# A graph layer's scatters one group further behind their gathers, and the next stage's first message gather ahead of the wait for them

### What is the reference?

```python
def _egnn_conv(x, src, dst, edge_attr, W_msg, W_edge, W_root, b):
    msg = x[src] @ W_msg + edge_attr @ W_edge
    agg = jax.ops.segment_max(msg, dst, num_segments=x.shape[0])
    agg = jnp.where(jnp.isneginf(agg), 0.0, agg)
    return agg + x @ W_root + b
c1 = leaky_relu(_egnn_conv(x, src, dst, edge_attr, W1_msg, W1_edge, W1_root, b1))
c2 = leaky_relu(_egnn_conv(c1, src, dst, edge_attr, W2_msg, W2_edge, W2_root, b2))
x = layernorm(x + c2)
# attention over the same edges: q from src nodes, k and v from dst nodes
scores = clip(einsum("ehd,ehd->eh", q, k), -10.0, 10.0)
w = exp(scores) / (segment_sum(exp(scores), src)[src] + 1e-8)
out = layernorm(x + x + segment_sum(w[:, :, None] * v, src))
# 50000 nodes, 25000 edges sorted by dst, 96 features, 32 edge features, 4 heads, float32
```

### What was edited?

Layer 2's puts run three groups behind their fetch (`BEHIND = 3`) where they ran two. `m12` and the two rings of semaphores of its puts and stores get four buffers each in place of three. The store of layer 2's rows to `m2_table`, issued by SyncE, still follows two groups behind. Attention's message buffer `m2_got` is moved to the end of the arena, past everything that layer 2 uses, and the first message fetch of attention is issued after the wait for the stores to `m2_table` but ahead of the wait for the puts; in attention's loop group 0 then has its destination fetch alone.

```diff
--- before.py
+++ after.py
@@ -47,6 +47,7 @@
     NODE = 3 * D
     RAW_NODES = 3
     LAG = 2
+    BEHIND = 3
     SET = 4 * TG
     CH = TILES // 2
     CW = P + 2
@@ -158,17 +159,17 @@
         carve = carver(rest, ARENA - first_free)
         m1_got = carve(3, TG, D)
         c1T = carve(2, GE)
-        m12 = carve(3, TG, 2 * D)
         matched = carve(TG, GE, dt=BF16)
-
-
-        carve = carver(arena, ARENA)
+        m12 = carve(BEHIND + 1, TG, 2 * D)
+        in_use = first_free + 3 * TG * D + 2 * GE + TG * GE // 2 + (BEHIND + 1) * TG * 2 * D
+
+
+        carve = carver(arena, ARENA - 2 * TG * D)
         raw_nodes = [carve(TG, NODE) for _ in range(RAW_NODES)]
         raw_ends = [carve(TG, NODE) for _ in range(2)]
         unit_xT = carve(2, GE)
         unit_c1T = carve(2, GE)
         dst_pre = carve(TG, D)
-        m2_got = carve(2, TG, D)
         endsT = carve(2, GE)
         q_sb = carve(TG, D)
         same = carve(SAME)
@@ -186,6 +187,8 @@
         rstd = carve(2, SET)
         shift = carve(2, 2 * TG)
         both_rstd = carve(2, TG)
+        m2_got = arena[:, ARENA - 2 * TG * D:ARENA].rearrange("p (a b c) -> p a b c", b=TG, c=D)
+        assert in_use <= ARENA - 2 * TG * D
 
 
         carve = carver(arena, ARENA)
@@ -289,8 +292,8 @@
         c_max_done = sem("c_max_done")
         c_back_done = sem("c_back_done")
         c_rows_made = sem("c_rows_made")
-        c_stored = ring("c_stored", 3)
-        c_put = ring("c_put", 3)
+        c_stored = ring("c_stored", BEHIND + 1)
+        c_put = ring("c_put", BEHIND + 1)
         c_counted = sem("c_counted")
 
         x_copied = sem("x_copied")
@@ -456,7 +459,7 @@
                 b = g - 2
                 if b >= 0:
                     wait(sp, c_rows_made, b + 1)
-                    sp.dma_start(edge_rows(m2_table, b), m12[:, b % 3, :, D:2 * D]).then_inc(c_stored[b % 3], 16)
+                    sp.dma_start(edge_rows(m2_table, b), m12[:, b % (BEHIND + 1), :, D:2 * D]).then_inc(c_stored[b % (BEHIND + 1)], 16)
 
             wait_all(sp, c_put, PUT)
             wait_all(sp, c_stored, 16)
@@ -541,13 +544,13 @@
             pool.wait_ge(a_stored, 16 * G)
             pool.wait_ge(ends_zeroed, 32)
             pool.wait_ge(ptr_made, 1)
-            for g in range(G + 2):
+            for g in range(G + BEHIND):
                 if g < G:
                     wait(pool, c_root_done, g - 2)
                     for j in range(TG):
                         t = g * TG + j
                         fetch(m1_got[:, g % 3, j, :], m1_table, ptr[:, t:t + 1], c_got[g % 3])
-                b = g - 2
+                b = g - BEHIND
                 if b == 0:
                     pool.wait_ge(puts_made, 1)
                     pool.wait_ge(agg_zeroed, 16 * G)
@@ -557,11 +560,17 @@
                     for j in range(TG):
                         t = b * TG + j
                         pool.indirect_dma_start(
-                            out=node_table, in_=m12[:, b % 3, j, :], in_offset=None,
+                            out=node_table, in_=m12[:, b % (BEHIND + 1), j, :], in_offset=None,
                             out_offset=bass.IndirectOffsetOnAxis(ap=put_agg[:, t:t + 1], axis=0),
-                        ).then_inc(c_put[b % 3], 16)
+                        ).then_inc(c_put[b % (BEHIND + 1)], 16)
+
+            def fetch_m2(s):
+                for j in range(TG):
+                    t = s * TG + j
+                    fetch(m2_got[:, s % 2, j, :], m2_table, ptr[:, t:t + 1], e_m2_got[s % 2])
 
             wait_all(pool, c_stored, 16)
+            fetch_m2(0)
             wait_all(pool, c_put, PUT)
             pool.wait_ge(sums_zeroed, 16 * (G + 2))
             pool.wait_ge(x_copied, 16 * G)
@@ -574,10 +583,9 @@
                     for j in range(TG):
                         t = s * TG + j
                         fetch(raw_ends[s % 2][:, j, :], node_table[0:N, :], dst_t[:, t:t + 1], e_dst_got[s % 2])
-                    wait(pool, e_src_added, s - 1)
-                    for j in range(TG):
-                        t = s * TG + j
-                        fetch(m2_got[:, s % 2, j, :], m2_table, ptr[:, t:t + 1], e_m2_got[s % 2])
+                    if s > 0:
+                        wait(pool, e_src_added, s - 1)
+                        fetch_m2(s)
                 b = s - 3
                 if b >= 0:
                     wait(pool, *turn(e_put, b - 1, PUT))
@@ -628,12 +636,12 @@
                     nc.scalar.copy(featT[0:D, 1 - u, :], bank[0][0:D, 0:GE]).then_inc(c_xT_made, 1)
                 if b >= 0:
                     wait(act, c_back_done, b + 1)
-                    nc.scalar.copy(m12[:, b % 3, :, D:2 * D], bank[5 + 2 * (b % 2)][:, 0:TG * D].rearrange(
+                    nc.scalar.copy(m12[:, b % (BEHIND + 1), :, D:2 * D], bank[5 + 2 * (b % 2)][:, 0:TG * D].rearrange(
                         "p (j d) -> p j d", d=D)).then_inc(c_rows_made, 1)
                 if 0 <= g < G:
-                    wait(act, *turn(c_put, g - 3, PUT))
-                    wait(act, *turn(c_stored, g - 3, 16))
-                    nc.scalar.copy(m12[:, g % 3, :, 0:D], group_c(g)).then_inc(c_m1_copied, 1)
+                    wait(act, *turn(c_put, g - BEHIND - 1, PUT))
+                    wait(act, *turn(c_stored, g - BEHIND - 1, 16))
+                    nc.scalar.copy(m12[:, g % (BEHIND + 1), :, 0:D], group_c(g)).then_inc(c_m1_copied, 1)
 
             wait_all(act, c_put, PUT)
             wait_all(act, c_stored, 16)
```

### Where does the old version spend its time?

One profiled execution on the slowest core, in us unless ns is written; L12 is line 12 of the kernel. 1 busy time (PEld: TensorE's weight loads), 2 busy tenths in 40 slices (PEclk: granted clock), 3 DMA queues, 4 the chain that ended last, 5 costly groups with the idle time before them and its releaser, 6 DMA issues.

```text
span 1881.4 us, 26739 instructions
## 1 busy us (share of the span) xinstructions
PE 1276.0 (68%) x7942; PEld 981.5 (52%) x7942; DVE 1273.5 (68%) x4651; ACT 854.4 (45%) x1851; POOL 1354.5 (72%) x1215
## 2 busy tenths in 40 slices
PE   4776665565555455589989898898989889980000
PEld 3444444343443344367768777777767777760000
DVE  6787864343344344478777787777778787777997
ACT  1121212121121121247566565666656565666998
POOL 7777757777777777777877777787787877843442
PEclk9888877778787777689999999999999999995555
DMA  8999967977777767356666666666666666645674
GB/s 245 290 295 283 288 176 201 237 188 187 174 182 190 184 167 185 98 146 165 145 149 147 145 156 151 151 144 147 150 142 157 152 149 146 145 102 190 239 239 169
DMA packets 323253, 338.49 MB, mean 180 GB/s; under 512 B 159820, under 2 KB 279206, under 8 KB 323110
## 3 DMA queue, kind: packets, MB, share of 16 engines
q1 hardware_dynamic: 257253, 249.61, 44.7%
q0 software_dynamic: 65856, 87.18, 25.0%
HBM read 209.30 MB, written 146.56 MB: 189 GB/s over the span
## 4 chain that ended last, share of the span: by engine, by line
POOL 15%; DVE 12%; DMA 11%; PE 8%; issue 7%; ACT 4%; SPq 1%; DVEq 0%; ACTq 0%; POOLq 0%
POOL arena L514 9%; DMA arena<-node_table 7%; POOL sum_table L587 6%; PE bank L1148 4%; DVE arena L854 4%; DMA arena<-node_table,dst_t 3%; PE bank L1113 2%; DVE arena L929 1%; DVE arena L1004 1%; ACT L681 1%; PE bank L1130 1%; PE bank L1109 1%; DVE arena L987 1%; DVE arena L877 1%; DVE arena L882 1%
## 5 line engine op out<-in xcount | busy, mean ns | idle before, releaser
L514 POOL DMA_INDIRECT arena<-m_table,ptr x392 | 381.5, 973 | 132.3 <-issue 116.4
L587 POOL DMA_INDIRECT sum_table<-arena,put_sum x196 | 316.3, 1614 | 77.4 <-issue 56.7
L514 POOL DMA_INDIRECT arena<-node_table,dst_t x196 | 203.7, 1039 | 65.2 <-issue 58.7
L559 POOL DMA_INDIRECT node_table<-arena x196 | 192.9, 984 | 68.8 <-issue 54.9
L821 DVE TENSOR_TENSOR arena<-bank,arena 96x512 f32<-96x512 f32 x49 | 33.6, 687 | 292.4 <-ACT arena L624 292.4
L514 POOL DMA_INDIRECT kept_x<-x,arena x196 | 187.6, 957 | 59.7 <-issue 59.7
L643 ACT ACTIVATE arena<-bank 96x512 f32<-96x512 f32 (+1 forms) x294 | 151.4, 532 | 156.3 <-PE bank L1113 152.8
L1067 PE MATMUL bank<-ident,arena 128*96 128x128 f32 x392 | 76.4, 357 | 201.5 <-DMA arena<-m_table,ptr 201.5
L1113 PEld LDWEIGHTS bank<-ident,arena 128*96 128x96 f32 x1176 | 152.9, 174 | 110.8 <-issue 62.0
L624 ACT ACTIVATE arena<-bank 96x512 f32<-96x512 f32 x49 | 29.1, 594 | 392.6 <-PE bank L1067 388.0
L1067 PEld LDWEIGHTS bank<-ident,arena 128*96 128x96 f32 x392 | 63.9, 220 | 240.8 <-DMA arena<-m_table,ptr 237.0
(11 more groups left out here) (139 smaller groups left out, 3101.6 us busy)
## 6 DMA issues: line engine op xcount, KB each, us to landing
arena<-node_table SPq DMA_DIRECT2D x98, 576.0 KB, 5.6
node_table<-arena SPq DMA_DIRECT2D x49, 768.0 KB
sum_table<-arena SPq DMA_DIRECT2D x51, 400.0 KB, 6.7
arena<-sum_table SPq DMA_DIRECT2D x48, 400.0 KB, 3.8
arena<-x_columns SPq DMA_DIRECT2D x98, 192.0 KB, 4.2
node_table<-x SPq DMA_DIRECT2D x48, 384.0 KB, 6.1
out<-arena SPq DMA_DIRECT2D x48, 384.0 KB, 2.9
arena<-src_line SPq DMA_DIRECT2D x98, 128.0 KB, 4.5
```

The lines of the kernel that those rows point to most:

```text
L514: return pool.indirect_dma_start(out=into, out_offset=None, in_=table, in_offset=bass.IndirectOffsetOnAxis(ap=idx, axis=0)).then_inc(done, 16)
L559: pool.indirect_dma_start(out=node_table, in_=m12[:, b % 3, j, :], in_offset=None, out_offset=bass.IndirectOffsetOnAxis(ap=put_agg[:, t:t ...
L587: pool.indirect_dma_start(out=sum_table, in_=sums[:, b % 3, j, :], in_offset=None, out_offset=bass.IndirectOffsetOnAxis(ap=put_sum[:, t:t ...
```

### How fast was the old version?

| | |
|---|---|
| time, median of 3 runs | 1876.91 us (1874.4 to 1885.05) |
| the profiled execution's own time | 1883.11 us |
| its span in the profile | 1881.4 us |
| GpSimd (POOL) busy | 1354.5 us, 72% |
| TensorE (PE) busy | 1276.0 us, 68% |
| VectorE (DVE) busy | 1273.5 us, 68% |
| ScalarE (ACT) busy | 854.4 us, 45% |
| layer 2, first fetch to last put on GpSimd | 263.9 to 773.3 us |
| attention, first fetch on GpSimd | 775.6 us |

### Did it help?

Change in run time: -0.5%.

The kernel after takes 1872.16 us (median, 1868.9 to 1878.06), the kernel before on the same occasions 1883.44 us (1873.97 to 1887.68). The ratio is 0.995, 95% interval 0.9937 to 0.9963: about 9.4 us faster, 7.0 to 11.9 us by the interval. The two medians differ by more, 11.3 us, and the two means by less, 8.9 us, since the 20 executions of before fall into two groups: eight took 1874.0 to 1877.9 us, twelve 1882.0 to 1887.7 us, and none lies between. Two of the three behind the median of 1876.91 us given above are of the lower group. The traced execution of before, 1883.11 us, is of the upper one.

The account below looks back on a forecast made before the run. The prediction took GpSimd, which only issues indirect transfers, as the bound. Minus 9 us from layer 2's waits and 0, within 1.5 us, at the boundary took 1876.9 to 1868 us, range 1861 to 1877.

Parts of the forecast that it names:

- minus 9 us: Whole kernel: 9.1 us of real waits gone in layer 2, boundary with attention worth 0; 1876.9 to 1868 us.
- GpSimd bounds both stages and only real waits can be won: Layer 2 and attention: GpSimd busy 369.0 of 493 and 700.8 of 887 us, the rest almost all 0.30 us issue gaps.
- 9.1 us of waits lie in layer 2 and all would go: Ahead of layer 2's puts: waits of 8.5 and 5.1 us, less 4.5 us ordinary gap; all expected to go.
- every put move some 10 us later: Layer 2: each put becomes one fetch group and one put group later, some 10 us, against a longest wait of 2.6 us.
- the early message fetch is worth nothing, within 1.5 us: Layer 2 to attention boundary: the fetch fills 2.0 us of idle, given back at the third destination fetch; worth 0.
- The 2.0 us that GpSimd wins at the boundary: Between last put and first destination fetch: GpSimd idles 2.29 us, 2.0 us more than the gap; the early fetch fills it.
- the sum that frees the buffer 1 to 2 us later: Start of attention: first data 3 us later moves this sum 1 to 2 us; the third destination fetch waits for it.
- the deeper ring brings no new wait on ScalarE: Layer 2: depth between a put and the reuse of its buffer stays the same, so no new wait on ScalarE.

### Why was the prediction right, and where a step missed?

The main cause of the gain of about 9.4 us, 1883.44 to 1872.16 us by the medians (ratio 0.995, interval 0.9937 to 0.9963) is that GpSimd, which does nothing in layer 2 but issue transfers, no longer waits for rows when it comes to a put, but for the very first one. With the distance of three groups alone the ratio was 0.9944 (0.9925 to 0.9962); with the early fetch alone it was 1.0012 (0.9989 to 1.0034); with four buffers and the old distance 1.0009 (0.9989 to 1.003). The traces together, one execution each, in us, with the waits for ScalarE ahead of the puts counted beyond the ordinary 0.30 us:

| kernel | distance | layer 2, first fetch to last put | those waits | stretch less waits |
|---|---|---|---|---|
| before, first trace | 2 | 509.4 | 9.1 | 500.3 |
| before, second trace | 2 | 510.8 | 11.5 | 499.3 |
| early fetch alone | 2 | 509.0 | 9.6 | 499.4 |
| four buffers alone | 2 | 512.9 | 13.6 | 499.3 |
| after | 3 | 501.7 | 2.6 | 499.1 |
| distance alone | 3 | 502.1 | 2.8 | 499.3 |
| distance, two issues early | 3 | 501.6 | 2.4 | 499.2 |
| puts one group behind | 1 | 831.3 | 332.0 | 499.3 |

The last column is the floor of 392 issues, and it is the same in every kernel within 1.2 us. The distance sets only the waits: 332 us at one group, about 11 at two, about 2.6 at three. The means of the stretches are 510.5 us at two groups and 501.8 us at three: 8.7 us of the 9.4.

The forecast time of 1868 us was minus 9 us counted from 1876.9 us, the median of three executions. Counted from the 1883.44 us of all twenty, the same minus 9 us gives 1874 us, against 1872.16 measured.

**That GpSimd bounds both stages and only real waits can be won: right.** The table's last column shows it for layer 2. In the steady part of attention GpSimd was busy 599.8 of 750 us over 494 instructions, and 494 gaps of 0.30 us are 148 us more: 748 of 750.

**That 9.1 us of waits lie in layer 2 and all would go: the sum right, its parts not.** The forecast let every put move some 10 us later against the fetch it depends on. For the first put that is wrong: ahead of it there is no earlier put to move, so it moves by one fetch group, 5.0 us. It waited 2.6 us in the first trace of before and still 2.9 us in the kernel after. That the sum came out all the same is luck in part: 2.6 us was a short case. The second trace of before and two variants with the same distance had 7.3, 7.5 and 7.1 us, and three kernels with the longer distance 2.9, 3.1 and 2.7 us. Leaving the short case out, that wait shrinks by 4.4 us (7.3 to 2.9 us), about the size of the 5.0 us fetch group; with it, by 3.2 us (6.1 to 2.9 us). The later waits were 6.8, 4.5, 2.4 and 6.8 us at distance two, 5.1 us on the mean, and went to zero beyond the gap. These 3.2 and 5.1 us are the 8.3 us of waits in the table's means. The forecast should have split the two.

**Why the later waits existed.** The rows of a group are made only after the next group's fetch has landed, since TensorE turns (transposes) them behind its work on that fetch. One such case in the trace of before (timeline, all engines):

```profile
629.85 0.95 POOL L514 DMA_INDIRECT arena<-m_table,ptr  x1 [0.30 <-issue]
...
638.30 2.02 PE L1067 MATMUL bank<-ident,arena 128*96 128x128 f32 x8 [10.21 <-DMA arena<-m_table,ptr]
...
640.97 0.85 PE L1080 MATMUL bank<-ident,arena 96*128 96x96 f32 x4
...
641.85 0.48 ACT L631 COPY arena<-bank 128x384 f32<-128x384 f32 x1
...
642.61 1.00 POOL L559 DMA_INDIRECT node_table<-arena  x1 [1.59 <-ACT arena L631]
```

From the end of the last issue, 630.80, to the data's use at 638.30 it took 7.5 us here, against 2.7 us for one group of the kernel with puts one group behind. GpSimd had one put group and one more fetch group to issue meanwhile, 10.2 us, and the rows took 11.5 us from the same point to 642.33. A third group adds another 10 us, and such a landing is hidden: at distance three no later wait is beyond the gap. The Trainium skill, "DMA: Bandwidth & Descriptors", section "Anatomy of one DMA — SWDGE (gpsimd) path", gives about 2.0 us plus bytes over 436e3; for the 49 KB of one fetch that would be an estimate of 2.1 us. In the trace of before the 196 fetches of layer 2 took 2.5 to 9.1 us from issue to landing, median 4.4, so here the measurement decides, and it is the tail that matters.

**That the early message fetch is worth nothing, within 1.5 us: right, with one term mis-sized.** The first pair of traces pointed to 2.6 us, but the part alone gave none. From layer 2's last put to the start of attention's last put, kernels without the early fetch took 914.1, 915.7, 913.5 and 913.7 us, those with it 914.8 and 911.5, and the one with half of it 912.0: 1.5 us less on the means, inside the scatter. The 2.0 us that GpSimd wins at the boundary it loses at the third destination fetch, which waited 2.1 and 2.5 us for its buffer. The forecast had the sum that frees the buffer 1 to 2 us later against the last put. It was 0.2 us later in the kernel after than in the first trace of before, 21.3 us in place of 21.1: the first destination rows reached TensorE 3.1 us later (12.2 in place of 9.0 us after the last put), but the chain from there to the sum was 2.9 us shorter (9.2 in place of 12.1). Two things shortened it. In before TensorE first idled for VectorE's work on the message group; in after that work was done before. And the steps behind it ran at another granted clock. Timeline of before, then of after:

```profile
789.18 1.09 PE L1130 MATMUL bank<-ident,kept_x 128*96 128x128 f32 x4 [1.35 <-DVE kept_x L901]
...
791.34 1.86 PE L1124 MATMUL bank<-w2r,arena 97*128 97x96 f32 x8
```

```profile
782.62 0.60 PE L1138 MATMUL bank<-ident,kept_x 128*96 128x128 f32 x4
...
784.18 1.13 PE L1132 MATMUL bank<-w2r,arena 97*128 97x96 f32 x8 [0.32 <-DVE arena L885]
```

Windows over these steps, of before and then of after (from and to, length, busy time of PE, PEld, DVE, ACT and POOL, granted clock, DMA share, GB/s):

```profile
789.20:793.20 4.00, 4.00 (x15) 3.35 (x16) 1.28 (x5) 0.58 (x1) 2.99 (x4) 0.50 0.36 85
```

```profile
782.60:785.30 2.70, 2.38 (x18) 1.76 (x17) 0.69 (x1) 1.07 (x2) 2.00 (x3) 1.00 0.31 39
```

The transposes on L1130 of before (L1138 of after) started 3.3 and 1.7 us after the destination rows' last step ahead of them (L1113 and L1121), which is 1.6 of the 2.9 us. From there to ScalarE's copy it took 4.1 us at 1.2 GHz (0.50) in before and 2.7 us at 2.4 GHz (1.00) in after, which is the other 1.3 us. The clock differs from trace to trace, so part of this is chance: the sum came 21.1, 20.2, 21.3 and 20.5 us after the last put in the kernels without the early fetch, and 21.3 and 22.0 us in those with it, 0.9 us later on the means and just under the forecast's 1 to 2; with two of the four issues early it came after 19.6 us. With only two issues early that buffer was free in time, and the waits moved to the fourth and fifth destination fetch. The fifth came 54.0, 52.0, 52.7 and 52.5 us after the last put without the early fetch, and 51.6, 53.7 and 51.4 us with all or half of it. What is left for this part, if anything, is below about 2 us and stays open. Between the whole change and the distance alone the traces differ by 2.2 us in this stretch (911.5 and 913.7), while the ratios (0.995 and 0.9944) show nothing.

**That the deeper ring brings no new wait on ScalarE: right.** In layer 2 of before and of after no idle time of ScalarE is put down to a put or a store, and no stretch less waits at distance three is longer than at two.

### What carries over to other kernels?

Where one engine issues everything, price a change by the real waits ahead of its issues and by the floor of its issues, here 499 to 500 us whatever was done. A distance between a fetch and the work that depends on it has to cover the slow landings, not the median: here one group left 332 us of waits, two about 11 us, three about 2.6 us. Treat the first instance of a wait apart from the rest, since at the start of a pipeline an added group shifts less, and filling an idle gap gains nothing when a buffer downstream comes free no earlier.

### What did the runs show of the hardware that was not expected?

The first put's wait went with TensorE's granted clock in the first microseconds of layer 2. Windows over the start of layer 2, of the first trace of before, and then of its second trace (columns as above: PE busy first, granted clock third from the end):

```profile
262.00:272.00 10.00, 5.30 (x10) 2.04 (x11) 1.97 (x6) 0.58 (x1) 6.28 (x7) 0.50 0.51 91
272.00:286.00 14.00, 12.08 (x70) 8.91 (x70) 9.78 (x28) 5.29 (x11) 8.94 (x10) 0.90 0.47 99
```

```profile
262.00:272.00 10.00, 5.57 (x11) 2.27 (x12) 0.97 (x2) 0.58 (x1) 7.24 (x8) 0.50 0.62 91
272.00:286.00 14.00, 13.21 (x52) 9.26 (x51) 7.83 (x21) 3.54 (x7) 5.15 (x7) 0.61 0.34 60
```

In both the clock is at its lower level (0.50 of full speed, 1.2 GHz) up to 272 us, with TensorE busy for 5.3 and 5.6 of 10 us. In the first trace it was back at 2.4 GHz for most of the next 14 us (0.90), in the second for much less of it (0.61), and the second group's eight matmuls on L1067 took 1.04 and 1.91 us. The four steps on L1087, L1091, L1064 and L1067 took 4.2 us together in the first and 7.7 us in the second. With a first landing about 1 us later (8.7 in place of 7.7 us after the first fetch's start) that makes up 4.4 of the 4.7 us between waits of 2.6 and 7.3 us. The early fetch alone and the four buffers alone had a granted clock of 0.61 and 0.69 from 272 to 286 us and waits of 7.5 and 7.1 us. That the clock is a cause, and not only seen beside the longer wait, rests on the durations of these steps; no run changed the clock by itself. The Trainium skill, "TensorE: Matmul & The Clock Gate", Part 1 on the clock gate, says that an idle TensorE falls to half its clock; the trace agrees with 2.02 us after 10 us of waiting and 1.04 us without, for the same eight matmuls.

With the longer distance the times also scattered less: 20 executions of after lay within 9.2 us, the 20 of before beside them within 13.7 us; 12 with the distance alone lay within 7.5 us (1870.03 to 1877.55), the 32 of before beside them within 20.8 us (1874.06 to 1894.89). The counts differ, and 12 executions with four buffers and the old distance lay within 10.5 us, so it is not shown that the distance is the cause. Nor is it known what separates the short executions of before (1874.0 to 1877.9 us) from the others, since none of them was traced.
